# One transformer layer on 8 cores: filters, tokens and taps change their places in the load queues

### What is the reference?

```python
# table[r, f] = fir(coeffs[f], ramp)[r]      64 positions, 4 filters of 101 taps
idx = clip(round(|i - j| / (S - 1) * 63), 0, 63)
pos_bias[h, i, j] = sum_f table[idx[i, j], f] * Wpos[h, f]
logits = q @ k.T * 8 ** -0.5 + pos_bias        # 16 heads of 8
x = x + (softmax(logits) @ v) @ Wout.T         # q, k, v from layernorm(x)
h = (layernorm(x) @ Wm + bm) -> 8 slices of 16
w = softmax(h @ expert_emb); top 2 of 16
y = sum over the two of w * (gelu(h @ W1[e] + b1[e]) @ W2[e] + b2[e])
x = x + y @ Wo + bo
```

### What was edited?

On SyncE's queue the filters come first, then the second half of the key tokens. On ScalarE's queue the first half of the key tokens comes first, then the taps. Of the products of zeros three move from behind the taps' product to behind the bias product; their number stays. ScalarE copies the keys of the last group after the first two exponents instead of ahead of them. In the last step it takes the second exponent before the copy of the heads.

```diff
-WARM = {"taps": 6, "taps' copy": 4, "filters": 1, "tokens": 1, "tokens' copy": 2}
+WARM = {"taps": 6, "taps' copy": 1, "filters": 4, "tokens": 1, "tokens' copy": 2}
...
         def _(sp):
-            for half in range(2):
-                sp.dma_start(x_all[:, 2 * half:2 * half + 2, :], x_keys.rearrange("(j p) d -> p j d", j=KT)[:, 2 * half:2 * half + 2, :]
-                             ).then_inc(keys_in[half], 16)
+            sp.dma_start(fir[:], fir_in).then_inc(fir_loaded, 16)
+            sp.dma_start(x_all[:, 2:4, :], x_keys.rearrange("(j p) d -> p j d", j=KT)[:, 2:4, :]).then_inc(keys_in[1], 16)
             sp.dma_start(const_sb[:], const).then_inc(const_in, 16)
             sp.dma_start(wqk_sb[:].rearrange("p a h d -> p (a h d)"), wqk).then_inc(wqk_in, 16)
...
         def _(act):
+            act.dma_start(x_all[:, 0:2, :], x_keys.rearrange("(j p) d -> p j d", j=KT)[:, 0:2, :]).then_inc(keys_in[0], 16)
             act.dma_start(taps_raw[:], taps_in).then_inc(taps_loaded, 16)
-            act.dma_start(fir[:], fir_in).then_inc(fir_loaded, 16)
...
-            for g in range(2, G):
-                copy_keys(g)
+            copy_keys(2)
 
             for n in range(STEPS):
                 if n in SHIFTED:
                     copy_turned(n - 1)
                 else:
                     exponent(n, 0)
+                if n == STEPS - 1:
+                    exponent(n, 1)
                 if n - 1 in SUMMED_AFTER:
                     copy_heads(SUMMED_AFTER[n - 1])
-                if n in SHIFTED:
+                if n in SHIFTED or n == STEPS - 1:
                     continue
                 exponent(n, 1)
+                if n == 0:
+                    copy_keys(3)
```

### What did one profiled run look like?

One profiled execution on the slowest core, in us unless ns is written; L12 is line 12 of the kernel. 1 busy time (PEld: TensorE's weight loads), 2 busy tenths in 40 slices (PEclk: granted clock), 3 DMA queues, 4 the chain that ended last, 5 costly groups with the idle time before them and its releaser, 6 DMA issues.

```text
span 88.1 us, 1973 instructions; the slowest of 8 cores (85.3 to 88.1 us)
## 1 busy us (share of the span) xinstructions
PE 78.7 (89%) x719; PEld 50.6 (57%) x719; DVE 57.9 (66%) x172; ACT 58.6 (66%) x87; POOL 41.9 (47%) x66
## 2 busy tenths in 40 slices
PE   4959899779969999999989899899999999999970
PEld 1314447246738785777868598575468543625450
DVE  1464081466997699484489879746776789686830
ACT  1403462799597947595887854978979599897210
POOL 7867607598986033333948926450200560064500
PEclk9999999999999999999999999999855699999997
DMA  1960089899999992000000000000000000000011
GB/s 29 119 185 4 19 51 68 255 162 384 310 195 354 317 355 111 7 0 0 11 0 0 4 0 7 0 0 0 0 0 0 7 0 4 0 0 0 7 30 30
DMA packets 3938, 6.67 MB, mean 76 GB/s; under 512 B 356, under 2 KB 1560, under 8 KB 3928
## 3 DMA queue, kind: packets, MB, share of 16 engines
q1 hardware_dynamic: 3808, 6.32, 28.2%
q10 hardware_dynamic: 120, 0.22, 1.6%
HBM read 6.36 MB, written 0.18 MB: 74 GB/s over the span
## 4 chain that ended last, share of the span: by engine, by line
PE 54%; DMA 25%; SPq 6%; DVE 6%; ACT 3%; issue 2%; ACTq 1%
DMA strip<-bias_rows 17%; PE e_bank L891 8%; PE m_bank L902 8%; PE e_bank L1110 7%; PE s_bank L1038 7%; DMA fir<-in_fir 6%; SPq L279 5%; PE s_bank L879 5%; DVE kept L562 2%; PE s_bank L1019 2%; PE s_bank L959 2%; DMA bias_rows<-bias_sb 2%; PE m_bank L1066 2%; DVE probs_t L580 1%; ACT hid L503 1%
## 5 line engine op out<-in xcount | busy, mean ns | idle before, releaser
L562 DVE CUSTOM_DVE_ANT_0 kept<-s_bank,strip 128x512 f32<-128x512 f32 x32 | 21.4, 688 | 10.3 <-DMA strip<-bias_rows 5.2
L891 PE MATMUL e_bank<-const_sb,kept 128*128 128x128 f32 x128 | 19.8, 277 | 1.6 <-ACT kept L446 1.4
L891 PEld LDWEIGHTS e_bank<-const_sb,kept 128*128 128x128 f32 x128 | 14.5, 141 | 5.9 <-issue 1.6
L503 ACT ACTIVATE hid<-e_bank 128x1024 f32<-128x1024 f32 (+1 forms) x17 | 16.1, 982 | 2.6 <-PE e_bank L1110 2.5
L446 ACT ACTIVATE kept<-kept,lowest 128x512 f32<-128x512 f32 x24 | 16.7, 722 | 1.4 <-DVE lowest L562 1.4
L879 PE MATMUL s_bank<-k_pack,q_rows 128*128 128x512 f32 x24 | 11.6, 485 | 0.1
L352 POOL TENSOR_SCALAR kept<-kept,lowest 128x512 f32<-128x512 f32 x8 | 5.5, 694 | 11.9 <-DVE lowest L562 11.9
L902 PE MATMUL m_bank<-probs_t,v_ext 128*32 128x128 f32 x256 | 9.7, 275 | 0.6 <-ACT probs_t L456 0.6
L1110 PEld LDWEIGHTS e_bank<-h_pack,w_pack 64*128 64x128 f32 x64 | 5.3, 207 | 6.0 <-issue 2.7
L1110 PE MATMUL e_bank<-h_pack,w_pack 64*128 64x256 f32 x64 | 8.4, 349 | 0.3 <-ACT hid L503 0.2
L902 PEld LDWEIGHTS m_bank<-probs_t,v_ext 128*32 128x32 f32 x256 | 7.4, 109 | 2.1 <-issue 1.7
(11 more groups left out here) (163 smaller groups left out, 131.2 us busy)
## 6 DMA issues: line engine op xcount, KB each, us to landing
strip<-bias_rows SPq DMA_DIRECT2D x7, 514.0 KB, 12.3
small_sb<-in_small SPq DMA_DIRECT2D x1, 739.5 KB, 17.0
strip<-bias_rows SPq DMA_DIRECT2D x2, 257.0 KB, 6.8
w_raw<-in_w_rows SPq DMA_DIRECT2D x1, 512.0 KB, 14.3
x_all<-in_x_keys SPq DMA_DIRECT2D x2, 128.0 KB, 3.1
fir<-in_fir ACTq DMA_DIRECT2D x1, 192.0 KB, 5.4
const_sb<-in_const SPq DMA_DIRECT2D x1, 138.0 KB, 5.1
wqk_sb<-in_wqk SPq DMA_DIRECT2D x1, 128.0 KB, 4.8
```

Of the source, the lines that this page charges most:

```text
L503: nc.scalar.activation(hid[t][:, cp, 2 * ep:2 * ep + 2, parts, :].rearrange("p e a q -> p a e q"), e_bank[n % 2][:].rearrange("p (a e q) - ...
L562: nc.vector.tensor_tensor_reduce(out=kept[:, n % KEPT, a, :], in0=s_bank[r % RINGS][:], in1=strip[:, 2 * p + a, t:t + S], scale=1.0, scala ...
L891: last = nc.tensor.transpose(e_bank[e % 2][:, (a * KT + j) * 128:(a * KT + j + 1) * 128], kept[:, n % KEPT, a, j * 128:(j + 1) * 128], ident)
```

### How long did it take before?

| | before |
|---|---|
| time, median of 2 runs | 89.28 us (89.27 to 89.29) |
| the profiled execution's own time | 90.03 us |
| its span, slowest core | 88.1 us |
| spans of the 8 cores | 85.3 to 88.1 us |
| TensorE products, busy | 78.7 us (89%) |
| ScalarE busy | 58.6 us (66%) |
| VectorE busy | 57.9 us (66%) |
| GpSimd busy | 41.9 us (47%) |
| DMA in the chain that ended last | 25% of the span |

### What was expected?

The prediction took the bias path to bound the kernel: filters, bias product, store to DRAM, strips read back. Strips 1.2 us earlier gave 89.28 - 1.2 = 88.1 us, other terms inside slack or tenths; range 87.0 to 89.2.

### What happened to the run time?

New time over old: 0.9814, so faster.

The change makes the kernel faster: 87.99 us median of 11 runs (86.82 to 88.35), against 89.47 us for the kernel before (10 runs, 88.44 to 90.89). The ratio is 0.9814, 95% interval 0.9752 to 0.9875: 1.1 to 2.2 us of 89.47. Whether the gain is over 2% is not resolved. The ratio leaves out executions in which one die was disturbed, so it is not exactly the quotient of the medians.

A forecast was written before the change was run, and what follows sets the result against it.

The forecast's parts named there:

- The 1.2 us pass through: Bias store ends near 8.6 us instead of 9.82; with the strips' rate unchanged, 1.2 us reach 30.81 and mostly the end.
- forecast 5.1: Start of the bias product, claimed near 5.1 us, 1.7 us earlier, with filters estimated at 4.7 and taps near 5.0.
- About 3 us of slack with the tokens' path, and none with the filters': First scores began at 12.34 us, their sum waited for its strip until 16.55; so tokens could come later, filters could not.
- no longer holds up the first exponents: ScalarE's copy of the last keys, claimed to stop delaying the first exponents; no size given.
- is worth tenths either way: Order of the last step on ScalarE, claimed to be worth tenths of a us, gain or loss.
- Later tokens cost the projections 0.4 us: Tokens loaded later delay the projections by about 0.4 us, claimed to lie inside the slack.
- the zeros fill idle time: Products of zeros moved behind the bias product, claimed to fill idle time; no cost given.

### Why was the prediction right in size and wrong in its path?

The forecast was 88.1 us (87.0 to 89.2); measured were 87.99. Size and direction were right. The path that gave the size was not: the 1.2 us that the forecast took from earlier strips did not come from there, and terms of ScalarE's order that it had put at nothing or at tenths gave about as much. That the two sums meet is luck.

- **The main cause.** The gain comes from ScalarE's program order. With only its two changes, the kernel took 0.9826 of the time before (0.9702 to 0.9950), which is the whole change's 0.9814 within the interval; with only the new load queues and moved zeros it took 1.0028 (0.9973 to 1.0082). In the kernel before, the first exponent stood behind the copy of the last group's keys, 2.02 us after the copy of the group before, on every core. After it is 0.7 us. This is not the clock alone: over all recorded executions, cores with a mean granted clock over 0.99 had spans of 85.9 and 85.5 us on average before (two series), 85.8 with the queues alone, 84.5 with ScalarE's order alone and 84.1 with the whole change.
- **"The 1.2 us pass through."** The forecast said that filters loaded earlier bring the strips of the bias 1.2 us earlier, and that this reaches the end. This is the step that failed. The bias product did start 1.4 us earlier (5.14 us, forecast 5.1), and the first strip was issued 0.93 us earlier; over all profiled executions with old and new queues it was 1.7 and 1.4 us, so both sizes were well forecast. But with the queues changed alone nothing came through, because in the kernel before the first exponent did not wait for its strip: it waited for ScalarE's copies, even on the cores whose strip came at 16.4 to 17.0 us, though there its input was done as little as 0.15 us (core 0) and 0.29 us (core 7) ahead of it. The chain of waits showed a strip at its end because the core on the page (7) had strip waits of 5.2 us; three of the eight cores had none.
- **About 3 us of slack with the tokens' path, and none with the filters'.** Wrong the same way. The slack was counted from first scores to first strip, and the keys' path does not end at the scores: the copies for groups 2 and 3 follow on ScalarE, ahead of the exponents. In the two profiled executions the keys came 0.6 us later, and this counted in full against the first exponent: it gained 0.71 us, which is 1.32 from the order (2.02 - 0.70) less 0.60.
- **The keys' copy "no longer holds up the first exponents".** Named, but given no price. It was the largest term: 1.3 us between the copy of group 2's keys and the first exponent, and with it a wait of TensorE of 1.18 us behind which the granted clock fell to 0.50 on 3 of 8 cores. With the new queues but the old order of ScalarE, four products of zeros in that wait took the time from 1.0028 to 0.9905 of the kernel before (intervals 0.9973 to 1.0082 and 0.9842 to 0.9968), and the 8.6 us from the first transposes of exponents to the first sums with the values, on four cores, became 7.4 on all eight. Moving the copy of the last group's keys alone gave 0.9930 (0.9854 to 1.0007), because the exponent then waited for strips, up to 2.2 us behind the copy instead of 0.7.
- **The last step's order "is worth tenths either way".** Too vague. Putting the last exponent ahead of the copy of the heads, and nothing else, gave 0.9911 (0.9862 to 0.9960), about 0.8 us; the traces show 0.63 us of it.
- **Later tokens cost the projections 0.4 us.** The keys' copy was 0.6 us later in the two profiled executions, and 0.35 us by the mean of all with the old and the new queues. But late tokens are not the whole of it: five products of zeros lay in front of their transposes, and with three of them left out these started at 6.90 us instead of 8.25. The forecast had the zeros fill idle time.
- **What the earlier strips did.** They keep the new order from being spent on strip waits: these were 3.4 us a core with ScalarE's order alone and 0.9 with everything. The median core took 85.1 us with ScalarE's order alone (median of four executions) and 84.3 with everything (twelve), about 0.8 us; the measured times do not resolve it.
- **What no step of the forecast had.** The slowest core of the profiled execution had a later fall of the granted clock, from 61 us on after (core 1) and from 63 us on before (core 7), which cost 1.7 us on that core. In 9 of 12 recorded executions of the kernel after, the slowest core had a mean granted clock of 0.953 to 0.961, as that core; the two fastest, at 86.8 and 86.9 us, had no such core. The measured 87.99 us holds this fall, and its cause stays open.

The Trainium skill, page "TensorE: Matmul & The Clock Gate", section "What's actually happening", says that "the default state is throttled, and activity releases the throttle". From 18 to 28 us the trace agrees: the granted clock was 0.50 behind an idle stretch of 1.18 us, though on four of eight cores only, and 1.00 on all eight when that stretch was filled with products of zeros. The later fall it does not bear out: TensorE was busy for 1.84 and 2.00 us of the 2 us windows ahead of and at it.

### What carries over to other kernels?

Before a transfer that ends a chain is made earlier, look at what else the waiting engine's program puts between its input and its work, and compare that gap over all cores: a gap that is the same on every core (2.02 us here) is program order, one that varies (no strip wait on three cores, 5.4 us on another) is data. In a kernel timed by its slowest core, price a wait of TensorE with the clock that it may lose behind it, here 1.2 us on top of 1.2 us of wait. Two limits that lie side by side are moved together: the keys' copy moved alone gave 0.6 us, with an interval that just reaches nothing, and the new queues and moved zeros alone gave nothing, and strip waits went from 1.9 to 3.9 us a core as soon as the keys' copy was moved.

### What did the runs show of the hardware?

- Products ran at the lower rate early in the span although the granted clock read 1.00. In the kernel after, TensorE waited for the taps behind its six first products of zeros, and on five of eight cores (one before) the bias product then took 1.07 us instead of 0.63, and the five products of zeros behind it 2.3 us. Weight loads of core 1 after, each of one product of zeros:

```profile
6.92 0.15 PEld L795 LDWEIGHTS e_bank<-zeros 128*128 128x128 bf16 x1 [0.27 <-issue]
...
7.35 0.15 PEld L795 LDWEIGHTS e_bank<-zeros 128*128 128x128 bf16 x1 [0.28 <-issue]
...
7.78 0.15 PEld L795 LDWEIGHTS e_bank<-zeros 128*128 128x128 bf16 x1 [0.28 <-issue]
```

  They are 0.43 us apart, and on core 4 all five took 1.25 us. The Trainium skill, page "TensorE: Matmul & The Clock Gate", section "Wait — 56ns, not 53.3ns?", gives 426.7 ns from start to start for products of 512 columns at 1.2 GHz and 215.7 ns at 2.4 GHz; the trace agrees with the first. Early in a span the spacing of equal products tells the rate, and the granted clock of this profile did not.
- The same wait of 1.18 us was followed by a granted clock of 0.50 on some cores and not on others of one execution (4 of 8 with only the new load queues and moved zeros), so one profile of one core can miss it. Products of zeros in the wait removed it on all eight.
- A second fall to 0.50 came 6.5 to 6.7 us behind the first expert product on one core of four of the eight profiled executions, and cost 1.7 to 1.8 us on that core. In those 6.5 us TensorE was at no time idle for more than 0.1 us.
- The load of the taps, 2.1 KB, was used at 4.04 to 4.80 us behind 128 KB of tokens on the same queue, where at the head of its queue it was there by 3.85 us on every core.
